# Exact statistics with help from VectorE, and a bias added in PSUM: a recurrent scan beside a GpSimd chain

## The chip, the cores and the metric

The kernel runs on one core of a Trainium2 chip. The metric is the device time in microseconds of one execution, as the median of several runs. One engine each does matrix products (TensorE, PE in the rows), elementwise work and reductions (VectorE, DVE), activations (ScalarE, ACT) and general work (GpSimd, POOL); SyncE (SP) issues the DMAs. They run on their own and meet at semaphores.

## The reference

The input x has 64 sequences of 64 tokens with 128 channels. Four residual blocks follow each other: `x = x + block(layernorm(x))`. The change lies in the first, an attention decoder that steps through the 64 tokens:

```python
def _layernorm(x, eps=1e-05):
    m = mean(x); v = var(x)
    return (x - m) / sqrt(v + eps)
def step(carry, x):                      # x: one token, normalised
    h, stopped = carry
    stop = logical_or(stopped, mean(x) == 0)
    logits = concatenate([x, h]) @ W_attn.T + b_attn
    aw = softmax(logits)
    applied = aw @ enc
    comb = relu(concatenate([x, applied]) @ W_comb.T + b_comb)
    h_new = tanh(comb @ W_ih.T + b_ih + h @ W_hh.T + b_hh)
    out = h_new @ W_out.T + b_out
    out = where(stop, 0, out)
    h = where(stop, h, h_new)
```

The condition `mean(x) == 0` is on the normalised token: it is true only where the rounded quotients sum to exactly zero. The kernel therefore computes those quotients a second time, exactly as rounded, only to get the stop flags. The other blocks (a mixture of 16 experts, slot attention with three iterations, a mixture of 8 experts) aren't touched.

## The kernel before

The 4096 tokens lie in 32 tiles of 128 tokens (two sequences a tile), in 8 groups of four tiles. The program is a list of instructions for each engine, written by hand, with semaphores named by S("..."). Phases end at `phase_end`: each engine drains, adds to a counter and waits until all four have done so.

**Preparation.** VectorE takes statistics of X in four chunks (`stats`), ScalarE takes the roots (sdx), VectorE inverts them (rsx) and normalises (`normalise`, L1454). TensorE transposes the normalised tiles (`turn_x`, L1635) and ScalarE keeps them in two forms (`keep_x`, L1570 and L1572); VectorE makes low parts (`low_x`, L1461). The encoder rows are folded with half of W_comb: `fold(n)` multiplies a group of ctxT by the scaled WcaT into one of banks 4 to 6 (L1646), over two matmuls with one row of weights that put b_comb there first (L1642). The bank is then read by ScalarE (`ew_high`, L1578) and by VectorE (`ew_low`, L1465), which give the fp16 parts of the folded matrix; `fold(n)` waits for `ew_low(n - 3)`. A scale per row (srow, irow, L1490 to L1494) keeps them in range. Last come the attention logits of x (XL, L1669 on TensorE, L1519 on VectorE). `scan_begin` joins TensorE, VectorE and ScalarE.

**Scan.** The batch is split in two halves of 32, and `pair(a, ta_, b, tb_, end, begin)` interleaves the end of one half's step with the begin of the other's. On each engine a loop of 63 turns holds two pairs. On VectorE a pair has, in this order: the inverse of the softmax sum (L1527), the sum of the attended parts and the relu (L1530, L1531, L1533), the weights in two parts (L1537, L1538), the row maximum of the logits (L1541), and the low part of h (L1545).

**Exact statistics.** GpSimd runs beside the scan, from `scan_begun` on: the mean in the reference's order of additions, the centred rows `cen` (L1331), the variance, the root by a power and two corrections each with an inverse by a power (L1363, L1365), the inverse root by a power (L1374), then a loop over 32 tiles (L1388 to L1402) that corrects the quotient of each element, and sums over the quotients (L1406 to L1414). The loop's first three operations split `cen` in a high and a low part by Veltkamp's product with 4097. At `quotients_summed` (L1415) VectorE takes the flags (L1556), TensorE adds them up along the tokens (L1721) and VectorE turns the counts into `keep` (L1558). GpSimd then makes three bf16 parts of b_out (L1419 to L1427), and the phase ends. The next phase begins with L803 on ScalarE, L981 and L985 on TensorE and SP's load of weights (L1232).

Of the kernel before, what the change touches and what calls it, by code (L numbers as in the profile page):

```python
# [48 lines left out]
VELTKAMP = 4097.0  # L49
XHAT_BOUND = 12.0  # L50
# [48 lines left out]
def program(nc, d, out):  # L99
    ctx = ExitStack()  # L100
    with ctx:
# [25 lines left out]
        xhat = R23[:, 0:NT * C].rearrange("p (j c) -> p j c", j=NT)  # L127
        xhT = R45[:, 0:NT * C].rearrange("p (t b) -> p t b", t=NS)
# [64 lines left out]
        ctxmax, scol, b_cs, splitter = (sb(n, [P, 1]) for n in ("ctxmax", "scol", "b_cs", "splitter"))  # L193
# [7 lines left out]
        brow2 = sb("brow2", [1, 2, C], F16)  # L201
        ones1 = sb("ones1", [1, P], F16)
# [9 lines left out]
        ch = ring[1][0][:, 0:C]  # L212
        absw, mB, srow, irow = (ring[2][0][:, i * C:(i + 1) * C] for i in range(4))
        onesM, absx = (ring[2][1][:, i * C:(i + 1) * C] for i in range(2))
        brow = ring[2][1][0:1, 2 * C:3 * C]
# [1034 lines left out]
        psL = [bank[g][0:BG, 0:NS] for g in range(2)]  # L1250
        psT = [bank[2 + g][:, 0:BG] for g in range(2)]
# [21 lines left out]
        def _(pool):  # L1273
# [23 lines left out]
            own(pool.memset(splitter[:], VELTKAMP))  # L1297
# [12 lines left out]
            ptt, pts = pool.tensor_tensor, pool.tensor_scalar  # L1310
            pool.wait_ge(S("scan_begun"), 3)
# [20 lines left out]
            own.sync()  # L1332

# [50 lines left out]
            with pool.Fori(0, NT) as j:  # L1384
                own.loop(j, 15)
                c, q = one(cen, j), one(xhat, j)
# [16 lines left out]
                own.end(NT, 15)  # L1403
# [13 lines left out]
            pool.wait_ge(s_w, 16 * 7)  # L1417
            only = [ident[:, k:k + 1].to_broadcast([P, C]) for k in range(3)]
            own(pool.tensor_copy(bout3[:], ROW["b_out"]))  # L1419
            own(ptt(cl, ROW["b_out"], bout3[:], ALU.subtract))  # L1420
            own(ptt(pr2, bout3[:], only[0], ALU.mult))
            own(pool.tensor_copy(bout3[:], cl))
            own(ptt(er, cl, bout3[:], ALU.subtract))
            own(ptt(pr, bout3[:], only[1], ALU.mult))
            own(ptt(pr2, pr2, pr, ALU.add))
            own(ptt(er, er, only[2], ALU.mult))
            own(ptt(bout3[:], pr2, er, ALU.add))  # L1427
# [5 lines left out]
        def _(dve):  # L1433
# [45 lines left out]
            own.do(dve.memset(ones1[:], 1.0))  # L1479
# [3 lines left out]
            own(stt(absx, ident[:], b_cs[:], absx, ALU.mult, ALU.add))  # L1483
# [4 lines left out]
            normalise(3)  # L1488
# [6 lines left out]
            own.do(tt(W["WcaT"], W["WcaT"], irow, ALU.mult))  # L1495
# [14 lines left out]
            for n in range(3):  # L1510
                low_x(n + 3)
                ew_low(n)
            low_x(6)
            low_x(7)
            for n in range(3, NG):
                ew_low(n)
            for n in range(NG):
                dve.wait_ge(S("xl_ready"), n + 1)
                tt(XL[0:NB, n * 8:(n + 1) * 8, :], bank[n % 4][0:NB, :].rearrange("b (t l) -> b t l", l=NS),  # L1519
                   battn[:].unsqueeze(1).to_broadcast([NB, 8, NS]), ALU.add).then_inc(S("xl_taken"), 1)  # L1520
            scan_begin(dve)


            def pair(a, ta_, b, tb_, end, begin):
                if b is not None:
                    dve.wait_ge(S(f"exp_ready{b}"), tb_ + 1)
                    dve.reciprocal(rsum[b][:], esum[b][:]).then_inc(S(f"sum_inverted{b}"), 1)  # L1527
                if end:
                    dve.wait_ge(S(f"attended{a}"), ta_)
                    own(dve.tensor_reduce(psS[a], psC[a].rearrange("p (b k) -> p b k", k=2), AX_X, ALU.add))  # L1530
                    tsc(comb16[a][:, 0], psS[a], 0.0, None, ALU.max).then_inc(S(f"comb_ready{a}"), 1)  # L1531
                    dve.wait_ge(S(f"comb_ready{a}"), ta_ * 2 - 1)
                    stt(comb16[a][:, 1], psS[a], 0.0, comb16[a][:, 0], ALU.max, ALU.subtract)\  # L1533
                        .then_inc(S(f"comb_ready{a}"), 1)
                if b is not None:
                    dve.wait_ge(S(f"turned{b}"), tb_ + 1)
# [11 lines left out]
            with dve.Fori(1, NS) as t:  # L1548
                own.loop(t - 1, 4)
                pair(0, t, 1, t - 1, True, True)  # L1550
                pair(1, t, 0, t, True, True)
                own.end(NS - 1, 4)
# [11 lines left out]
        def _(act):  # L1564
# [61 lines left out]
        def _(pe):  # L1626
# [11 lines left out]
            def fold(n):  # L1638
                if n >= 3:
                    pe.wait_ge(S("ew_taken"), n - 2)  # L1640
                for k in range(2):
                    mm(bank[4 + n % 3][:], ones1[:], brow2[:, k:k + 1].to_broadcast([1, TPG, C]), start=(k == 0),  # L1642
                       stop=False, skip_group_check=True)
                for q in range(TPG):
                    j = n * TPG + q
                    last = mm(bank[4 + n % 3][:, q * C:(q + 1) * C], ctxT[:, j * P:(j + 1) * P], W["WcaT"],  # L1646
                              start=False, stop=True, skip_group_check=True)
                last.then_inc(S("ew_ready"), 1)
# [3 lines left out]
            pe.transpose(bank[7][0:1, 2 * C:3 * C], COL["b_comb"], ident[:])  # L1652
# [124 lines left out]
```

## Time and profile before

| | us |
|---|---|
| median of 3 runs (1220.32 to 1221.79) | 1220.85 |
| the profiled execution | 1220.83 |
| its span, first to last instruction | 1219.1 |
| TensorE busy | 976.5 (80%) |
| VectorE busy | 765.0 (63%) |
| ScalarE busy | 587.7 (48%) |
| GpSimd busy | 554.0 (45%) |

The span is what the profile shows from the first to the last instruction; the execution's time has 1.7 us more around it. A busy share is an average over phases with different limits, so the stages have to be read one by one. In the page's 40 slices TensorE is at 9 tenths from slice 3 on, at the lower of its clocks, drops to 1 and 3 tenths in slices 14 and 15, and is busy at the full clock in the last ten.

### The profile page before, as it was taken

How to read it: one execution, taken by the hardware profiler on the slowest of the kernel's cores; microseconds unless marked ns; L12 is line 12 of the kernel's file. 1: busy time of each engine (PE TensorE's matmuls, PEld its weight loads, DVE VectorE, ACT ScalarE, POOL GpSimd, SP SyncE). 2: the span in 40 equal slices, each digit the busy share in tenths (PEclk: the TensorE clock that was granted, in tenths of full speed). 3: DMA queues.
4: the chain of work that ended last, by engine and by line, in shares of the span. 5: the costliest groups of instructions: out<-in, count | busy, mean ns of one | idle time of the engine just before them, and what ended most of it. 6: DMA issues, size and time to landing. Idle time of an engine off the chain costs nothing.

```text
span 1219.1 us, 33650 instructions
## 1 busy us (share of the span) xinstructions
PE 976.5 (80%) x10748; PEld 767.8 (63%) x10748; DVE 765.0 (63%) x3138; ACT 587.7 (48%) x1766; POOL 554.0 (45%) x1099
## 2 busy tenths in 40 slices
PE   2989999999999913867772766657678999999998
PEld 1677777777777713743561544445466888888887
DVE  7555555555555502478779999989965555555555
ACT  5534444444444402525666878888772222222222
POOL 2079877777777764302238485674880000000000
PEclk9965555555555555559896887878758999999999
DMA  4000000000000001010400000000000000000000
GB/s 181 1 1 0 0 0 0 0 0 0 0 0 0 0 1 52 0 70 2 173 1 1 2 1 1 1 1 2 1 0 1 9 9 9 0 9 9 9 9 9
DMA packets 3880, 17.16 MB, mean 14 GB/s; under 512 B 1009, under 2 KB 1137, under 8 KB 3057
## 3 DMA queue, kind: packets, MB, share of 16 engines
q1 hardware_dynamic: 3824, 16.52, 3.5%
q8 instruction: 23, 0.38, 0.1%
q14 instruction: 33, 0.26, 0.1%
HBM read 14.42 MB, written 2.10 MB: 14 GB/s over the span
## 4 chain that ended last, share of the span: by engine, by line
PE 29%; DVE 14%; POOL 6%; ACT 3%; issue 3%; ACTq 0%; DVEq 0%; POOLq 0%; PEldq 0%
PE bank L1205 15%; PE bank L1198 9%; DVE bn L447 2%; DVE R L728 2%; POOL rs L460 1%; POOL rs L503 1%; DVE mv L451 1%; POOL ring L512 1%; DVE ring L716 1%; PE bank L1156 1%; DVE ring L601 1%; POOL ve L459 1%; PE bank L1169 1%; POOL nm L458 1%; PE bank L1125 1%
## 5 line engine op out<-in xcount | busy, mean ns | idle before, releaser
L971 ACT ACTIVATE ring<-bank 128x512 f32<-128x512 f32 x128 | 76.6, 598 | 218.4 <-PE bank L1205 212.0
L1205 PE MATMUL bank<-zT_high_,weights_halves 128*128 x512 | 166.2, 406 | 6.5 <-DVEq L314 3.3
L1680 PEld LDWEIGHTS bank<-awb,W1B 128*128 128x128 f16 x4096 | 119.0, 104 | 22.3 <-issue 21.5
L790 DVE TENSOR_TENSOR ring<-ring,bank 128x512 f32<-128x512 f32 x128 | 88.1, 688 | 70.9 <-PE bank L1205 57.3
L1680 PE MATMUL bank<-awb,W1B 128*128 128x4 f16 x4096 | 129.6, 167 | 0.4 <-DVE awb L1538 0.4
L1198 PEld LDWEIGHTS bank<-W1B,ring 128*128 128x128 f32 x1024 | 123.0, 192 | 4.7
L1198 PE MATMUL bank<-W1B,ring 128*128 128x128 f32 x1024 | 123.3, 275 | 0.0
L778 DVE SCALAR_TENSOR_TENSOR X<-bank,R,X 128x128 f32 x256 | 72.1, 344 | 64.0 <-PE bank L1198 64.0
L1205 PEld LDWEIGHTS bank<-zT_high_,weights_halves 128*128 128x128 f32 x512 | 93.1, 191 | 24.7 <-issue 7.2
L1205 PE MATMUL bank<-zT_low,weights_halves 128*128 x256 | 102.1, 399 | 0.0
L1616 ACT ACTIVATE h<-bank,b_h 128x32 f32<-128x32 f32 x128 | 36.7, 287 | 111.1 <-PE bank L1698 111.1
L1541 DVE TENSOR_REDUCE nmax<-bank 32x1 f32<-32x64 f32 x128 | 27.2, 212 | 79.6 <-PE bank L1704 79.6
L503 POOL TENSOR_TENSOR rs<-ve,mhalf 128x4 f32<-128x4 f32 x64 | 72.1, 1127 | 5.3
L1690 PE MATMUL bank<-odd_even,weight 32*64 32x32 f32 x512 | 54.2, 292 | 19.3 <-ACT weight L1612 1.6
L1169 PE MATMUL bank<-wsq,ring 128*128 128x128 f32 x192 | 35.6, 342 | 42.0 <-ACT ring L942 42.0
L1125 PE MATMUL bank<-ident,ring 128*128 128x128 f32 x224 | 44.9, 335 | 27.0 <-ACT ring L919 24.6
L1690 PEld LDWEIGHTS bank<-odd_even,weight 32*64 32x64 f32 x512 | 40.7, 199 | 36.0 <-issue 34.2
L1125 PEld LDWEIGHTS bank<-ident,ring 128*128 128x128 f32 x224 | 33.2, 174 | 47.3 <-ACT ring L919 26.9
L919 ACT ACTIVATE ring<-R,rs 128x128 f32<-128x128 f32 x192 | 61.3, 402 | 2.5 <-POOL rs L503 2.4
L447 DVE BATCH_NORM_STATS2 bn<-R 128x6 f32<-128x128 f32 x288 | 61.9, 277 | 0.8
L1169 PEld LDWEIGHTS bank<-wsq,ring 128*128 128x128 f32 x192 | 30.0, 238 | 47.7 <-ACT ring L942 47.2
L1609 ACT ACTIVATE bank<-bank,nmax 32x64 f32<-32x64 f32 x128 | 34.3, 268 | 48.5 <-DVE nmax L1541 48.5
(380 smaller groups left out, 2397.6 us busy)
## 6 DMA issues: line engine op xcount, KB each, us to landing
X<-x_dram SPq DMA_DIRECT2D x4, 512.0 KB, 5.8
R<-ctxT_dram SPq DMA_DIRECT2D x1, 2048.0 KB, 12.4
R<-ctx_tok_dram SPq DMA_DIRECT2D x1, 2048.0 KB, 7.6
R<-condb_dram SPq DMA_DIRECT2D x1, 2048.0 KB, 7.8
W1B<-wgu_dram SPq DMA_DIRECT2D x1, 2048.0 KB, 12.3
out_dram<-X SPq DMA_DIRECT2D x8, 256.0 KB, 2.0
W1B<-wgf_dram SPq DMA_DIRECT2D x1, 1024.0 KB, 4.8
W1B<-wdn_dram SPq DMA_DIRECT2D x1, 1024.0 KB, 14.9
```

The source lines that it names most:

```text
L447: own.do(dve.bn_stats(bn6[w][u][:, q], one(src, n * TPG + q)))
L503: root = pool.tensor_tensor(rs[0][u][:], ve[0][u][:], mhalf[:], ALU.pow)
L778: own.do(stt(one(X, j), bank[6 + e % 2][:, q * C:(q + 1) * C], one(cw, j)[:, e:e + 1], one(X, j), ALU.mult, ALU.add))
L790: tt(ring[2 + f][e % 2][:], ring[f][e % 2][:], bank[2 + f][:], ALU.mult).then_inc(S("prod"), 1)
L919: last = act.activation(dst, src, ACT.Copy, scale=rs[0][u][:, q:q + 1])
L971: act.activation(ring[f][e % 2][:], bank[f][:], ACT.Silu).then_inc(S("ffn_silu"), 1)
L1125: last = pe.transpose(bank[u][:, q * C:(q + 1) * C], src, ident[:])
L1169: last = mm(bank[4 + u][:, q * C:(q + 1) * C], ring[2][u][:, q * C:(q + 1) * C], W["w2"], start=True, stop=True)
L1198: last = mm(bank[6 + e % 2][:, q * C:(q + 1) * C], ring[2 + f][e % 2][:, q * C:(q + 1) * C], wdn[:, e * FC + f, :], start=(f == 0), stop=( ...
L1205: last = mm(ps, wgu2[w_][:, e, at:at + P], zT2[z_][:, ds(n * 512, 512)], start=(i == 0), stop=(i == 2))
L1680: last = mm(psC[g][:, 4 * p:4 * p + 4], EWp[i][:, g * (BG // 2) + p, :], awb[g][:, 2 * p:2 * p + 2, :].rearrange("p b k -> p (b k)"), star ...
L1690: last = mm(psT[b][i * NS:(i + 1) * NS], weight[b][:], odd_even[:, i], start=True, stop=True)
```

## The change

Four things change.

- GpSimd's loop over the tiles no longer splits the centred rows. VectorE makes the high part, with a bitwise and of `cen` and a mask of the upper 20 bits, one tile in each of 32 turns of its scan loop (turns 10 to 41), into `cen_high`, behind the weights' second part and ahead of the row maximum. The mask lies in PSUM, bank 0, and is written ahead of the scan. VectorE's loop of 63 turns becomes three loops; GpSimd waits for `high_split` in each of its turns.
- The root and its inverse start from sdx and rsx of the preparation instead of three powers on GpSimd. The inverse of the last root stays a power.
- GpSimd makes the parts of b_out ahead of the scan.
- b_comb no longer comes in by two matmuls for each group. TensorE spreads it over 128 rows once, VectorE scales it (`brows`) and adds it to each folded group in its bank (`ew_bias`), and ScalarE waits for that. `normalise(3)` stands behind the row scales.

```diff
+        cen_high = R23[:, NT * C:].rearrange("p (j c) -> p j c", j=NT)
+        mask = bank[0][:, P:2 * P]
@@ GpSimd, ahead of the scan: the nine operations on b_out, moved here from behind quotients_summed
+            pool.wait_ge(s_w, 16 * 7)
+            own(pool.tensor_copy(bout3[:], ROW["b_out"]))
...
@@ GpSimd, beside the scan
             own.sync()
+            pool.nop().then_inc(S("centred"), 1)
-            own(ptt(std, var, half[:], ALU.pow))
+            own(pool.tensor_copy(std, sdx[:]))
             for _ in range(2):
-                own(ptt(inv, std, minus1[:], ALU.pow))
...
-                own(ptt(ta, ta, inv, ALU.mult))
+                own(ptt(ta, ta, rsx[:], ALU.mult))
@@ the loop over the tiles
-                own.apart(ptt(cl, c, splitter[:].to_broadcast([P, C]), ALU.mult))
-                own.apart(ptt(pr, cl, c, ALU.subtract))
-                own.apart(ptt(ch, cl, pr, ALU.subtract))
+                wait_apart(pool, S("high_split"), j + 1)
                 own.apart(ptt(cl, c, ch, ALU.subtract))
@@ VectorE, preparation
+            def ew_bias(n):
+                dve.wait_ge(S("ew_ready"), n + 1)
+                ps = bank[4 + n % 3][:].rearrange("p (j c) -> p j c", j=TPG)
+                tt(ps, ps, beside(brows), ALU.add).then_inc(S("ew_biased"), 1)
+            own(tsc(bdiag, ident[:], COL["b_comb"], None, ALU.mult))
             stats(3)
-            normalise(3)
             dve.wait_ge(S("pe_prepared"), 1)
...
-            own(tt(brow, bank[7][0:1, 2 * C:3 * C], irow[0:1], ALU.mult))
-            own(dve.tensor_copy(brow2[:, 0], brow))
-            tt(brow2[:, 1], brow, brow2[:, 0], ALU.subtract).then_inc(S("dve_prepared"), 1)
+            own.do(tt(brows, bank[7][:, 2 * C:3 * C], irow, ALU.mult))
+            normalise(3)
...
+            ew_bias(0)
+            for n in range(NG):
+                if n + 3 < NG:
+                    low_x(n + 3)
+                if n + 1 < NG:
+                    ew_bias(n + 1)
                 ew_low(n)
...
+            dve.wait_ge(S("xl_taken"), NG)
+            tsc(mask.bitcast(U32), ident[:].bitcast(U32), 0, HIGH12, ALU.bitwise_and, ALU.bitwise_or)
+                .then_inc(S("mask_made"), 1)
             scan_begin(dve)
@@ VectorE, pair(), ahead of the row maximum
+                if tile is not None:
+                    tt(one(cen_high, tile).bitcast(U32), one(cen, tile).bitcast(U32), mask.bitcast(U32),
+                       ALU.bitwise_and).then_inc(S("high_split"), 1)
@@ VectorE, the loops
+            for first, last, split in ((1, SPLIT, False), (SPLIT, SPLIT + NT, True), (SPLIT + NT, NS, False)):
+                if split:
+                    dve.wait_ge(S("mask_made"), 1)
+                    dve.wait_ge(S("centred"), 1)
+                with dve.Fori(first, last) as t:
...
@@ ScalarE, ew_high
-                act.wait_ge(S("ew_ready"), n + 1)
+                act.wait_ge(S("ew_biased"), n + 1)
@@ TensorE
-                for k in range(2):
-                    mm(bank[4 + n % 3][:], ones1[:], brow2[:, k:k + 1].to_broadcast([1, TPG, C]), start=(k == 0),
-                       stop=False, skip_group_check=True)
...
-            pe.transpose(bank[7][0:1, 2 * C:3 * C], COL["b_comb"], ident[:])
+            mm(bank[7][:, 2 * C:3 * C], onesM, bdiag, start=True, stop=True)
```

## Rows read from the trace of the kernel before

**Rows 1.** Busy time by stage: us of stretch, busy of each engine, clock, DMA.
```profile
69.00:433.30 364.30, 340.26 (x6650) 258.20 (x6650) 195.85 (x1022) 176.69 (x769) 287.78 (x666) 0.51 0.00 0
433.30:472.00 38.70, 0.64 (x2) 0.50 (x2) 0.37 (x2) 0.00 (x0) 22.98 (x50) 0.50 0.00 0
472.00:1219.10 747.10, 592.58 (x3850) 477.85 (x3850) 523.83 (x1962) 378.57 (x966) 232.83 (x354) 0.85 0.04 15
```
**Rows 2.** The waits: who waited for whom, us in total, times, longest.
```profile
DVE tok L1556 <- POOLq L1415: 35.3, 1, 35.3
...
POOL a L1317 <- DVEq L284: 27.8, 1, 27.8
```
**Rows 3.** Timeline (start, us, engine, line, work, idle before), end of the scan.
```profile
432.32 0.24 PE L1698 MATMUL bank<-comb,WihT_parts 128*128 128x32 f16 x2
...
432.95 0.31 ACT L1619 ACTIVATE R<-bank,b_h 128x32 f32<-128x32 f32 x1
```
**Rows 4.** Timeline, from the flags to the next phase.
```profile
467.60 0.18 DVE L1556 TENSOR_SCALAR tok<-tok 128x32 f32<-128x32 f32 x1 [35.34 <-POOLq L1415]
467.69 0.29 POOL L1419 CAST bout<-rows 128x128 bf16<-128x128 f32 x1 [0.17 <-POOL tok L1414]
...
468.51 0.19 DVE L1558 TENSOR_SCALAR tok<-bank 128x32 f32<-128x32 f32 x1 [0.73 <-PE bank L1721]
...
471.95 0.33 SPq L1232 DMA_DIRECT2D W1B<-wgf_dram  x1
```
**Rows 5.** Timeline of GpSimd, two of the four powers.
```profile
125.00 5.46 POOL L1363 TENSOR_TENSOR tok<-tok,half 128x32 f32<-128x32 f32 x1
130.54 5.43 POOL L1365 TENSOR_TENSOR tok<-tok,minus 128x32 f32<-128x32 f32 x1
```
**Rows 6.** Timeline of GpSimd, heads of two loop turns.
```profile
165.90 0.40 POOL L1388 TENSOR_TENSOR ring<-R,splitter 128x128 f32<-128x128 f32 x1 [0.27 <-POOL tok L1381]
...
167.66 0.46 POOL L1391 TENSOR_TENSOR ring<-R,ring 128x128 f32<-128x128 f32 x1
...
174.37 0.40 POOL L1388 TENSOR_TENSOR ring<-R,splitter 128x128 f32<-128x128 f32 x1 [0.50 <-POOL R L1402]
```
**Rows 7.** Timeline of VectorE, one half step of the scan.
```profile
106.09 0.21 DVE L1541 TENSOR_REDUCE nmax<-bank 32x1 f32<-32x64 f32 x1 [0.63 <-PE bank L1704]
...
106.23 0.41 DVE L1545 TENSOR_TENSOR h<-h 128x32 f16<-128x32 f32 x1
...
108.92 0.21 DVE L1541 TENSOR_REDUCE nmax<-bank 32x1 f32<-32x64 f32 x1 [0.63 <-PE bank L1704]
```
**Rows 8.** Timeline of the preparation, TensorE, VectorE and ScalarE.
```profile
30.94 2.14 PE L1635 MATMUL bank<-ident,R 128*128 128x128 f32 x8 [2.83 <-DVE R L1454]
...
31.82 0.28 DVE L1490 TENSOR_SCALAR ring<-bank 128x128 f32<-128x128 f32 x1
...
33.77 0.29 DVE L1495 TENSOR_TENSOR wsq<-wsq,ring 128x128 f32<-128x128 f32 x1
...
35.83 2.08 PE L1646 MATMUL bank<-wsq,R 128*128 128x128 f32 x8
...
41.02 1.03 PE L1642 MATMUL bank<-brow,ones 1*128 1x512 f16 x2
...
41.98 2.08 PE L1646 MATMUL bank<-wsq,R 128*128 128x128 f32 x8
42.05 2.45 ACT L1570 ACTIVATE R<-bank 128x512 f16<-128x512 f32 x1
42.21 0.69 DVE L1465 TENSOR_TENSOR W1B<-bank,W1B 128x512 f16<-128x512 f32 x1 [1.66 <-ACT W1B L1578]
...
45.14 0.65 ACT L1578 ACTIVATE W1B<-bank 128x512 f16<-128x512 f32 x1
...
58.82 9.29 PE L1669 MATMUL bank<-wat,R 128*64 128x64 f32 x128
```
**Rows 9.** Busy time by stretch, L1669 alone: TensorE, its loads, clock, DMA.
```profile
58.80:60.70 1.90, 1.88 (x18) 1.88 (x19) 1.00 0.00 0
```

More of the change, by code:

```diff
@@ L49 @@
 VELTKAMP = 4097.0
+SPLIT = 10
 XHAT_BOUND = 12.0
@@ L192, in program @@
         sdx, rsx = sb("sdx", [P, NT]), sb("rsx", [P, NT])
-        ctxmax, scol, b_cs, splitter = (sb(n, [P, 1]) for n in ("ctxmax", "scol", "b_cs", "splitter"))
+        ctxmax, scol, b_cs = (sb(n, [P, 1]) for n in ("ctxmax", "scol", "b_cs"))
         h = [sb(f"h{g}", [P, BG]) for g in range(2)]
@@ L200, in program @@
         comb16 = [sb(f"comb16{g}", [P, 2, BG], F16) for g in range(2)]
-        brow2 = sb("brow2", [1, 2, C], F16)
-        ones1 = sb("ones1", [1, P], F16)
         comb = [sb(f"comb{g}", [P, BG]) for g in range(2)]
@@ L211, in program @@
         cl, er, pr, pr2 = (ring[0][i // 2][:, i % 2 * C:(i % 2 + 1) * C] for i in range(4))
-        ch = ring[1][0][:, 0:C]
         absw, mB, srow, irow = (ring[2][0][:, i * C:(i + 1) * C] for i in range(4))
         onesM, absx = (ring[2][1][:, i * C:(i + 1) * C] for i in range(2))
-        brow = ring[2][1][0:1, 2 * C:3 * C]
+        bdiag, brows = (ring[2][1][:, i * C:(i + 1) * C] for i in (2, 3))
         gw1, gwq, gwv, wq_rows = (a16[:].rearrange("p j i -> p (j i)")[:, i * C:(i + 1) * C] for i in range(4))
@@ L1296, in _ @@
             own(pool.memset(minus1[:], -1.0))
-            own(pool.memset(splitter[:], VELTKAMP))
             own(pool.memset(ones3[:], 1.0))
@@ L1310, in _ @@
             ptt, pts = pool.tensor_tensor, pool.tensor_scalar
+            pool.wait_ge(s_w, 16 * 7)
+            only = [ident[:, k:k + 1].to_broadcast([P, C]) for k in range(3)]
+            own(pool.tensor_copy(bout3[:], ROW["b_out"]))
+            own(ptt(cl, ROW["b_out"], bout3[:], ALU.subtract))
+            own(ptt(pr2, bout3[:], only[0], ALU.mult))
+            own(pool.tensor_copy(bout3[:], cl))
+            own(ptt(er, cl, bout3[:], ALU.subtract))
+            own(ptt(pr, bout3[:], only[1], ALU.mult))
+            own(ptt(pr2, pr2, pr, ALU.add))
+            own(ptt(er, er, only[2], ALU.mult))
+            own(ptt(bout3[:], pr2, er, ALU.add))
             pool.wait_ge(S("scan_begun"), 3)
@@ L1384, in _ @@
             with pool.Fori(0, NT) as j:
-                own.loop(j, 15)
-                c, q = one(cen, j), one(xhat, j)
+                own.loop(j, 12)
+                c, ch, q = one(cen, j), one(cen_high, j), one(xhat, j)
                 rh_, rl_, rlo_ = (v[:, ds(j, 1)].to_broadcast([P, C]) for v in (rh, rl, rlo))
-                own.apart(ptt(cl, c, splitter[:].to_broadcast([P, C]), ALU.mult))
-                own.apart(ptt(pr, cl, c, ALU.subtract))
-                own.apart(ptt(ch, cl, pr, ALU.subtract))
+                wait_apart(pool, S("high_split"), j + 1)
                 own.apart(ptt(cl, c, ch, ALU.subtract))
@@ L1402, in _ @@
                 own.apart(ptt(c, q, er, ALU.add))
-                own.end(NT, 15)
+                own.end(NT, 12)
             c4 = cen.rearrange("p j (k i) -> p i j k", k=4)
@@ L1415, in _ @@
             pool.nop().then_inc(S("quotients_summed"), 1)
[L1417 to L1427, printed above, removed]
             phase_end(pool, 2)
@@ L1478, in _ @@
             own.do(dve.memset(onesM, 1.0))
-            own.do(dve.memset(ones1[:], 1.0))
             own(tsc(absx.bitcast(U32), W["WcxT"].bitcast(U32), MAGNITUDE, None, ALU.bitwise_and))
@@ L1482, in _ @@
             own(tsc(b_cs[:].bitcast(U32), COL["b_comb"].bitcast(U32), MAGNITUDE, None, ALU.bitwise_and))
-            own(stt(absx, ident[:], b_cs[:], absx, ALU.mult, ALU.add))
+            own.do(stt(absx, ident[:], b_cs[:], absx, ALU.mult, ALU.add))
+            own(tsc(bdiag, ident[:], COL["b_comb"], None, ALU.mult))
             dve.wait_ge(s_ctx, 16)
@@ L1494, in _ @@
             own(dve.reciprocal(irow, srow))
-            own.do(tt(W["WcaT"], W["WcaT"], irow, ALU.mult))
-            own(tt(brow, bank[7][0:1, 2 * C:3 * C], irow[0:1], ALU.mult))
-            own(dve.tensor_copy(brow2[:, 0], brow))
-            tt(brow2[:, 1], brow, brow2[:, 0], ALU.subtract).then_inc(S("dve_prepared"), 1)
+            tt(W["WcaT"], W["WcaT"], irow, ALU.mult).then_inc(S("dve_prepared"), 1)
+            own.do(tt(brows, bank[7][:, 2 * C:3 * C], irow, ALU.mult))
+            normalise(3)
             own(tt(W["WcxT"], W["WcxT"], irow, ALU.mult))
@@ L1509, in _ @@
             own.sync()
[L1510 to L1515, printed above, removed]
+            ew_bias(0)
[4 more added lines that the diff above has]
+                    ew_bias(n + 1)
                 ew_low(n)
@@ L1520, in _, with pair @@
                    battn[:].unsqueeze(1).to_broadcast([NB, 8, NS]), ALU.add).then_inc(S("xl_taken"), 1)
+            dve.wait_ge(S("xl_taken"), NG)
+            tsc(mask.bitcast(U32), ident[:].bitcast(U32), 0, HIGH12, ALU.bitwise_and, ALU.bitwise_or)                .then_inc(S("mask_made"), 1)
             scan_begin(dve)
-            def pair(a, ta_, b, tb_, end, begin):
+            def pair(a, ta_, b, tb_, end, begin, tile=None):
                 if b is not None:
@@ L1547, in _ @@
             pair(1, 0, 0, 0, False, True)
[L1548 to L1552, printed above, removed]
+            for first, last, split in ((1, SPLIT, False), (SPLIT, SPLIT + NT, True), (SPLIT + NT, NS, False)):
[3 more added lines that the diff above has]
+                with dve.Fori(first, last) as t:
+                    own.loop(t - first, 4)
+                    pair(0, t, 1, t - 1, True, True)
+                    pair(1, t, 0, t, True, True, t - SPLIT if split else None)
+                    own.end(last - first, 4)
             pair(0, NS, 1, NS - 1, True, False)
@@ L1646, in fold @@
                     last = mm(bank[4 + n % 3][:, q * C:(q + 1) * C], ctxT[:, j * P:(j + 1) * P], W["WcaT"],
-                              start=False, stop=True, skip_group_check=True)
+                              start=True, stop=True)
                 last.then_inc(S("ew_ready"), 1)
```

## The prediction

> **What bounds the kernel now.** I read the busy time by stage first. It cuts the execution into a preparation (0 to 69 us), the recurrent scan (69 to 433.3), a stretch of 38.7 us with almost nothing on TensorE, VectorE and ScalarE while GpSimd is busy for 23, and the rest, 747 us [rows 1]. The waits name that stretch: VectorE stands 35.3 us before the stop flags (L1556), and what releases it is GpSimd's signal at L1415 [rows 2]. The scan is over with TensorE's L1698 at 432.56 and ScalarE's L1619 at 433.26 [rows 3]; the flags come at 467.60, TensorE and VectorE are through with them at 468.70, GpSimd then spends its time from 467.69 on the parts of b_out, and the next phase opens at 471.95, where SP issues its load [rows 4]. So two chains run side by side from 69 us: the scan, and GpSimd's exact statistics, and the second is late by 38 us. Inside the scan the bound is latency: the row maxima of two successive half steps (L1541) stand 2.83 us apart (108.92 - 106.09), with 0.63 us of VectorE idle before each [rows 7].
>
> **GpSimd's chain.** (a) Three of four powers go: one is 5.54 us from start to start [rows 5]. The square root becomes a copy of what the preparation left, about 0.3; the two inverses become a read of rsx, at nothing. Saved: 3 x 5.54 - 0.3 = 16.3. (b) The loop over 32 tiles loses its first three operations. A turn is 174.37 - 165.90 = 8.47; L1388 to L1391 is 1.76 of it [rows 6]. It gains a wait for VectorE's high part. No such wait is in the loop now; between nothing and 0.5 us (the idle at the head of a turn, 0.50 [rows 6]) I take 0.15. A turn comes to 6.86, 32 of them save 51.5 (40 to 56). (c) The parts of b_out move ahead of the scan: 471.9 - 467.69 = 4.2 [rows 4]. There GpSimd stands for 27.8 us until the scan begins [rows 2]; without that cover the cost would be the same 4.2. Sum 72, so GpSimd would be through at about 400 even without an earlier start, 33 us before the scan. Its chain leaves the path, and what is late next is the scan. The high part of tile j is made in turn 10 + j, one in two half steps (5.66 us), from about 69 + 10 x 5.66 = 126 us on; GpSimd asks for the first at about 165.9 - 16.3 = 150 and then for one in 6.9 us, so it doesn't wait for VectorE; both move ahead together with the start of the scan.
>
> **What then ends the phase.** ScalarE at 433.26; the flags can go as soon as VectorE is free, but TensorE takes them only behind L1698, at 432.6. From the end of VectorE's flags (467.78) to the end of L1558 (468.70) is 0.9, so 433.5; add 0.1 for the phase's hand-over and the next phase opens at 433.6 in place of 471.95 [rows 3, 4]. **Gain 38.3.** Everything behind waits for that hand-over alone, SP's loads included, and moves with it: taken as 747 us, unchanged [rows 1].
>
> **The mask in the scan.** One 128x128 operation on VectorE in 32 of 63 turns, one operand in PSUM, queued behind L1538 and ahead of the maximum L1541, for which ScalarE's exponential and so the whole chain wait. No row shows it. From the nearest: 0.29 us for a 128x128 tensor_tensor (L1495), 0.69 for four times the columns with a PSUM operand (L1465) as the upper end [rows 8]. VectorE's idle at that place is 0.63 [rows 7], so 0.29 fits with 0.3 to spare for the computed addresses; at 0.69 the maximum is late by 0.1, 3 us in all. I take nothing. VectorE's loop is cut in three, with two more loop heads; between nothing and the 0.5 of GpSimd's loop head each [rows 6] I take 0.2 together. Where GpSimd reads at the same time, an operation with two SBUF inputs is stretched: L1545 takes 0.41 in one half step [rows 7], where L1558, as wide but with one input, takes 0.19 [rows 4]. The Trainium skill, page "SBUF — State Buffer", section "Who interferes with whom", has it that a VectorE instruction with two SBUF inputs contends with a GpSimd instruction that reads SBUF, and one with at most one SBUF input doesn't; by that rule the mask in PSUM costs its own length only. The trace agrees for L1545, and cannot show the other half.
>
> **The preparation.** The two bias matmuls of a group go: 41.98 - 41.02 = 0.96 each of 8 groups, 7.7 us of TensorE; a fold alone stays 2.0 [rows 8]. Two things give part of it back. First, normalise(3) now stands behind the row scales. They take from 31.82 to 34.06, with the wider product of the bias 2.4; so the last x transposes, which end at 33.08, end at about 35.4, and the first fold starts there instead of 35.83 [rows 8]: 0.45 gained where 0.96 was removed. Second, a bank of the three now passes VectorE (add, 0.69), ScalarE (high) and VectorE (low, 0.69) before it is free, and on ScalarE the high parts of groups 1 and 2 stand behind keep_x(6) and keep_x(7), 3.1 us each (42.05 to 45.14) [rows 8]. Followed group by group: folds 0 to 3 start at 35.4, 37.6 (a transpose lies between), 39.65, 41.65; VectorE, through with x and the scale of WihT at 38.2, adds group 0's bias by 38.95, ScalarE has its high part at 39.6, and after group 1's bias VectorE frees the bank at 41.1; ScalarE gives group 1's high part at 43.2 and group 2's at 46.8, the banks are free at 44.0 and 47.5, so fold 4 starts at 44.0 and fold 5 at 47.6; then VectorE, with three 0.7 operations in a group, paces 6 and 7 at 49.65 and 51.7. The attention logits' matmuls (L1669) start at 53.9 instead of 58.82 [rows 8]: 4.9 gained; between 0 (all of it given back) and 6.8 (TensorE never waits). Behind them stand the mask's own write (0.3) ahead of the scan and one uncertain thing, the clock: L1669 began with 18 instructions in 1.9 us, at which rate its 128 would take 13.5; they took 9.29, so the rate rose on the way, though the granted clock reads 1.00 from the start [rows 8, 9]. I put 0.5 for a later rise. **Gain 4.1.**
>
> **Sum.** 38.3 + 4.1 - 0.2 = 42.2. The profiled execution took 1220.83 (span 1219.1 and 1.7 around it), the median is 1220.85; so 1178.6, I say 1178.7.
>
> **The rivals.** *The mask delays the maximum* (13%). For it: the maximum is on the chain, and computed addresses come on top of 0.29. Against it: 0.63 of idle at that very place, in both half steps [rows 7]. Price: a delay of 0.2 in 32 turns is 6.4 us, 1185; the range of this case is 1181 to 1190. *GpSimd still ends last* (6%). It needs a loop turn that hardly shrinks: from 6.86 up by 33/32 = 1.0, so above 7.9. At an unchanged 8.47 it would end at 471.9 - 16.3 - 4.2 - 4.1 = 447.3 against the scan's 429.5, 18 us lost, 1196.5. For it speaks only that two engines now shake hands every tile. *The preparation gains nothing* (7%). Gaps in the fold stage leave TensorE at the lower of its clocks (1.2 GHz) for all of L1669: by [rows 9] L1669 takes 13.5 us, not 9.3; +4.2, 1182.9. The Trainium skill, page "TensorE: Matmul & The Clock Gate", section "What's actually happening", says the throttled clock is the default and activity releases it, which speaks against a stage that is less dense than before; the trace shows the rate rise inside L1669, where TensorE works without a gap. *Slower than before* (2%). One mechanism: the mask operation stalls in each of its 32 turns, on TensorE's writes to the same bank 0 or on GpSimd. It decides from 42.2/32 = 1.3 us of delay on, that is an operation of about 1.9 us; at 2.5 us the time would be 1220.8 + 32 x (2.5 - 0.63) - 42 = 1238. No 128x128 row here comes near: GpSimd's are 0.46 at most, and the stretched L1545 is 0.41 [rows 6, 7]. *It doesn't do what it says*: the roots of the preparation may leave the statistics less exact, which moves no time. My forecast has 72%.
>
> **How the numbers follow.** About 0.2% (2.4 us) is what can be told from no change. The forecast's own range is 1175 to 1183: below by a fold stage without waits (2) and a luckier clock (1 to 2), above by no gain in the fold stage. Taking in the mask's delay to 0.35 us a turn, 1174 to 1189 leaves out the GpSimd case, the slower one and bits of the others. Every case but the last is faster by more than 0.2%: faster 0.96, within 0.02, slower 0.02.
>
> **What would show it.** Right: the wait at L1556 of the new file is gone, the phase opens within 1 us of ScalarE's last tanh, near 429.5; four powers become one; GpSimd's loop turn is about 6.9 and its sums end near 396; the maxima in turns with the mask still stand 2.83 apart, with about 0.3 idle; L1669's group starts near 54. Wrong: half steps over 2.83 in the middle loop; GpSimd waiting on the high part; a fold stage that ends near 58; a rest that is not 747 us.

## The result and the profile after

The changed kernel takes 1174.16 us (median of 4, 1172.38 to 1175.54) against 1220.76 (4 runs, 1220.32 to 1221.79) in the same session: ratio 0.9616, 95% interval 0.9600 to 0.9633. The forecast was 1178.7: the direction and most of the size came as said (42.2 us forecast), and 4.5 us more went than that. The profiled execution took 1172.38, span 1170.7, 48.4 less than the span before.

Busy time by stage of the kernel after, cut at the start of the scan and at SP's load that opens the next phase (length, busy time of PE, PEld, DVE, ACT, POOL, granted clock, DMA share, GB/s), to be laid beside [rows 1]:

```profile
0.00:59.90 59.90, 29.10 (x232) 25.21 (x232) 48.86 (x159) 32.27 (x32) 14.61 (x38) 0.94 0.25 93
59.90:424.40 364.50, 341.03 (x6652) 258.49 (x6652) 206.87 (x1056) 177.41 (x769) 249.69 (x608) 0.50 0.00 0
424.40:1170.70 746.30, 589.76 (x3850) 476.94 (x3850) 523.68 (x1962) 378.72 (x966) 232.75 (x354) 0.85 0.04 15
```

The stretch of 38.7 us in which GpSimd worked alone is gone. The scan is as long as it was, with the mask in it, and GpSimd's busy time beside it is 249.7 in place of 287.8. Against the stages before: the preparation 9.0 shorter (68.94 to 59.90), the stretch between scan and phase 38.5 shorter, the rest 0.8 shorter. Together 48.4.

The end of the scan and what follows, timeline of the kernel after (start, us, engine, line, work, and in brackets the idle time before and its releaser), to be laid beside [rows 3, 4]:

```profile
423.22 0.17 DVE L1565 TENSOR_SCALAR tok<-tok 128x32 f32<-128x32 f32 x1
423.36 0.24 PE L1704 MATMUL bank<-comb,WihT_parts 128*128 128x32 f16 x2
...
423.99 0.32 ACT L1628 ACTIVATE R<-bank,b_h 128x32 f32<-128x32 f32 x1
424.12 0.19 DVE L1567 TENSOR_SCALAR tok<-bank 128x32 f32<-128x32 f32 x1 [0.72 <-PE bank L1727]
424.38 0.33 SPq L1231 DMA_DIRECT2D W1B<-wgf_dram  x1
```

VectorE makes the flags (L1565) without any idle ahead of them, where it stood 35.3 us [rows 2]. The load goes out 0.07 after ScalarE's last tanh and VectorE's L1567, which end together at 424.31.

GpSimd's timeline: the root is a copy (L1374), one power is left (L1384), and the heads of two successive loop turns stand 333.85 - 326.98 = 6.87 apart, where they stood 8.47 [rows 5, 6]:

```profile
116.18 0.21 POOL L1374 COPY tok<-sdx 128x32 f32<-128x32 f32 x1
...
128.42 5.47 POOL L1384 TENSOR_TENSOR tok<-tok,minus 128x32 f32<-128x32 f32 x1
...
326.98 0.45 POOL L1399 TENSOR_TENSOR ring<-R 128x128 f32 x1 [0.65 <-POOL R L1410]
...
333.85 0.46 POOL L1399 TENSOR_TENSOR ring<-R 128x128 f32 x1 [0.65 <-POOL R L1410]
```

All 31 steps from one head to the next are 6.87 to 6.92, so no turn waited for the high part. GpSimd's last sum ends at 391.7, 33 us ahead of the scan's end. It is now the engine that waits longest at this place, by the waits of the kernel after:

```profile
POOL nm L457 <- DVE mv L450: 77.7, 17, 38.5
```

VectorE in the scan, a half step with the mask and the one behind it, for [rows 7]:

```profile
119.10 0.29 DVE L1542 TENSOR_TENSOR R<-R,bank 128x128 uint32 x1
119.75 0.21 DVE L1546 TENSOR_REDUCE nmax<-bank 32x1 f32<-32x64 f32 x1 [0.36 <-PE bank L1710]
...
122.57 0.21 DVE L1546 TENSOR_REDUCE nmax<-bank 32x1 f32<-32x64 f32 x1 [0.62 <-PE bank L1710]
```

The mask takes 0.29 and leaves 0.36 of the idle; the maxima are 2.82 apart. What remains is the preparation. TensorE there, for [rows 8]; L1652 are the folds, L1675 the attention logits' matmuls:

```profile
34.78 1.58 PE L1652 MATMUL bank<-wsq,R 128*128 128x128 f32 x8
...
36.31 1.95 PE L1652 MATMUL bank<-wsq,R 128*128 128x128 f32 x16
...
39.51 1.16 PE L1652 MATMUL bank<-wsq,R 128*128 128x128 f32 x8 [1.24 <-DVE W1B L1467]
42.65 2.05 PE L1652 MATMUL bank<-wsq,R 128*128 128x128 f32 x8 [1.99 <-DVE W1B L1467]
46.28 4.85 PE L1652 MATMUL bank<-wsq,R 128*128 128x128 f32 x24 [1.58 <-DVE W1B L1467]
51.06 7.68 PE L1675 MATMUL bank<-wat,R 128*64 128x64 f32 x128
```

Two folds (16 instructions) take 1.95 where one took 2.08 [rows 8]; the fold at 42.65, after 2 us of idle, takes the old time again, and L1675 runs from its first instruction at 7.68 / 128 = 0.060 each, where its predecessor began at 1.9 / 18 = 0.106 [rows 9] and took 9.29. The busy time by stretch of the kernel after has the granted clock (seventh column) go down and come back: between 40.7 and 51.1 part of the time is at the lower level, 1.2 GHz, and behind it L1675 has the upper one, 2.4 GHz:

```profile
40.70:44.70 4.00, 2.05 (x8) 1.76 (x8) 1.97 (x4) 4.00 (x4) 3.32 (x8) 0.75 0.00 0
44.70:51.10 6.40, 4.78 (x26) 4.41 (x25) 5.51 (x9) 2.87 (x6) 0.00 (x0) 0.62 0.01 3
51.10:58.80 7.70, 7.64 (x129) 7.50 (x128) 6.59 (x12) 1.04 (x4) 0.00 (x0) 1.00 0.01 2
```

So the surprise seems to sit in the folds' clock, and most experiments are about it. The theory: the one-row bias matmuls held TensorE at its lower level until inside the logits, and taking them away lets it rise in the first folds. The rival: the time is their own 0.96 a group and a better overlap.

### The profile page after: what moved, and what is told of

Its sections match the earlier page's. It is cut to its first block, busy times and chain, and to the rows that moved or that the text cites. A ratio compares the mean times of both kernels' runs of the same rounds, so it can differ in the third digit from the quotient of the medians.

```text
span 1170.7 us, 33469 instructions
## 1 busy us (share of the span) xinstructions
PE 959.9 (82%) x10733; PEld 760.6 (65%) x10733; DVE 779.4 (67%) x3177; ACT 588.4 (50%) x1766; POOL 497.0 (42%) x1000
## 4 chain that ended last, share of the span: by engine, by line
PE 30%; DVE 14%; POOL 7%; ACT 4%; issue 3%; ACTq 0%; DVEq 0%; POOLq 0%; PEldq 0%
PE bank L1204 15%; PE bank L1197 10%; DVE bn L446 2%; DVE R L727 2%; POOL rs L459 2%; POOL rs L502 1%; DVE mv L450 1%; POOL ring L511 1%; DVE ring L715 1%; PE bank L1155 1%; DVE ring L600 1%; POOL ve L458 1%; PE bank L1168 1%; POOL nm L457 1%; PE bank L1124 1%
## 5 line engine op out<-in xcount | busy, mean ns | idle before, releaser
L1696 PEld LDWEIGHTS bank<-odd_even,weight 32*64 32x64 f32 x512 | 40.7, 200 | 36.3 <-issue 34.4
L1168 PEld LDWEIGHTS bank<-wsq,ring 128*128 128x128 f32 x192 | 29.4, 234 | 48.1 <-ACT ring L941 47.6
## 6 DMA issues: line engine op xcount, KB each, us to landing
W1B<-wdn_dram SPq DMA_DIRECT2D x1, 1024.0 KB, 15.3
```

The costliest lines, as they stand in the source:

```text
L1168: last = mm(bank[4 + u][:, q * C:(q + 1) * C], ring[2][u][:, q * C:(q + 1) * C], W["w2"], start=True, stop=True)
L1696: last = mm(psT[b][i * NS:(i + 1) * NS], weight[b][:], odd_even[:, i], start=True, stop=True)
```

## The experiments

Each ran against the kernel before on the same chip. Over all kernels the rest behind the phase's opening, the same code in all, took 744.7 to 749.5 us, so differences of 1 to 2 us in medians are not read; where a stage decides, its start in the trace is given. Such a start has a spread of its own. The kernel after, e9 and e10 share one order of work in the preparation, and their scans begin at 59.90, 60.83 and 60.71; with the preparation of the kernel before (68.94), up to the mask's write, e4, e5 and e6 give 68.21, 68.99 and 69.13. Differences up to 0.9 us between two single traces are therefore not read either.

**e1, only the bias matmuls gone.** From the kernel before; b_comb is left out of the result.

```diff
-                for k in range(2):
-                    mm(bank[4 + n % 3][:], ones1[:], brow2[:, k:k + 1].to_broadcast([1, TPG, C]), start=(k == 0), ...
```

> The kernel before with one edit: the two one-row bias matmuls of each fold are left out (b_comb is left out of the result). Clock theory: in the kernel before they hold TensorE at its lower clock (1.2 GHz) through the folds; without them the clock rises during the first folds, several of the eight folds take about 1.0 us instead of 2.05, L1669 runs at the higher rate from its start (7.7 us, not 9.3), and the scan begins 9 to 12 us earlier than at 68.9: about 1210. Length theory: only the matmuls' own 0.96 us a group go, each fold stays at 2.05, L1669 at 9.3, the scan begins 7.7 earlier: 1213. GpSimd's chain still ends last by 38 us in both.

Measured 1212.64, ratio 0.9933 (0.9917 to 0.9950). The scan begins at 59.80 and the next phase opens at 462.92, both 9.0 to 9.1 earlier than before. TensorE in the preparation of e1:

```profile
34.72 2.08 PE L1643 MATMUL bank<-wsq,R 128*128 128x128 f32 x8 [1.79 <-DVE brow L1498]
...
36.80 3.51 PE L1643 MATMUL bank<-wsq,R 128*128 128x128 f32 x24
...
51.07 7.90 PE L1666 MATMUL bank<-wat,R 128*64 128x64 f32 x128
59.80 0.30 PE L1699 MATMUL bank<-R,ident 128*32 128x64 f32 x2 [0.82 <-DVEq L284]
```

Three folds in 3.51, where each took 2.08: the rate doubles inside the second one. The time alone, 1212.64, is nearer to the 1213 of the length theory than to the 1210 of the clock theory; the folds and the scan's start decide, since under the length theory each fold would still take 2.05. This one edit has the whole preparation gain of the change; how it comes about is open until the next three.

**e2 and e7, two matmuls put back ahead of each fold of the kernel after.** Their result is overwritten by the fold. e2 has weights of one row, as before the change; e7 has weights of 128 rows. Type and count of columns are the same. The operation that fills the added tiles delays the last transposes by 0.3 to 0.4.

```diff
+                for k in range(2):
e2: +                mm(bank[4 + n % 3][:], ones1[:], brow2[:, k:k + 1].to_broadcast([1, TPG, C]), start=True, stop=True)
e7: +                mm(bank[4 + n % 3][:], full16[:], full16[:].unsqueeze(1).to_broadcast([P, TPG, C]), start=True, stop=True)
```

> The changed kernel with two one-row fp16 matmuls (weights of one partition, 512 columns) put back ahead of each fold; the fold overwrites them. Clock theory: TensorE falls back to its lower clock for the folds and the start of the logits' matmuls; folds take 2.05 us, the logits' matmuls 9 us or more, the scan begins at 65 to 67 instead of 59.9: 1179 to 1181. Length theory (the matmuls cost their own length and no more): folds as in the changed kernel, TensorE has about 5 us of waits in the stage that take up part of the 7.7, the scan begins at 62 to 64: 1176 to 1178.

> As the run with the one-row matmuls put back, but with weights of 128 partitions and real data, the same 512 columns. Clock theory (what holds the clock down is that one row does too little work, not the order of the instructions): the clock rises in the first folds and stays, two such matmuls take 0.45 us, folds 1.0, the scan begins at 60 to 62: 1174 to 1176. Length theory: the same as with one row, 1176 to 1178, or the same as each other.

Measured e2 1181.68, ratio 0.9677 (0.9661 to 0.9693); e7 1174.30, ratio 0.9618 (0.9602 to 0.9634), the time of the kernel after. TensorE in e2, one of eight equal groups and the logits:

```profile
50.40 1.03 PE L1655 MATMUL bank<-brow,ones 1*128 1x512 f16 x2
51.35 2.08 PE L1659 MATMUL bank<-wsq,R 128*128 128x128 f32 x8
...
59.29 8.53 PE L1682 MATMUL bank<-wat,R 128*64 128x64 f32 x128
68.98 0.30 PE L1715 MATMUL bank<-R,ident 128*32 128x64 f32 x2 [1.16 <-DVEq L285]
```

and in e7:

```profile
38.70 1.05 PE L1657 MATMUL bank<-wsq,R 128*128 128x128 f32 x8
39.59 0.59 PE L1653 MATMUL bank<-full 128*128 128x512 f16 x2
...
53.73 7.68 PE L1680 MATMUL bank<-wat,R 128*64 128x64 f32 x128
62.56 0.30 PE L1713 MATMUL bank<-R,ident 128*32 128x64 f32 x2 [1.15 <-DVEq L284]
```

With one row every fold takes 2.08 and the scan begins at 68.98, as it did before the change, 2 us later than the clock theory's 65 to 67; the length theory's 62 to 64 is out. With 128 rows both the folds and the added pair halve from the second fold on, except from 48.9 to 52.3, where the granted clock reads 0.50 and a fold takes 1.91. The columns that TensorE moves are the same, so the 6.4 between 68.98 and 62.56 are the clock's. The pairs cost 9.1 with one row and 2.7 with 128 against the 59.90 of the kernel after, 8.2 and 1.7 against e9's 60.83. The medians, 7.4 apart, agree; that of e7 doesn't show its 1.7 to 2.7.

**e11, the kernel before with its bias matmuls widened.** Weights of 128 rows of ones; rows 1 to 127 of what is moved are zero, so the sum is the old one.

```diff
-        brow2 = sb("brow2", [1, 2, C], F16)
-        ones1 = sb("ones1", [1, P], F16)
+        brow2 = sb("brow2", [P, 2, C], F16)
+        ones1 = sb("ones1", [P, P], F16)
...
+            own(dve.memset(brow2[:], 0.0))
...
-                    mm(bank[4 + n % 3][:], ones1[:], brow2[:, k:k + 1].to_broadcast([1, TPG, C]), start=(k == 0),
+                    mm(bank[4 + n % 3][:], ones1[:], brow2[:, k:k + 1].to_broadcast([P, TPG, C]), start=(k == 0),
```

> The kernel before with one edit: the two bias matmuls of a group have weights of 128 partitions (ones) and a moving tile whose rows 1 to 127 are zero, so they compute the same bias. By the clock theory with the rows as the cause, TensorE's clock rises in the folds as it did with the full matmuls put back: the scan begins at 61 to 64 instead of 68.9, 1213 to 1216. If zeros count as no work, as if the rows weren't there, the folds stay at 2.05 us and the time at 1220.5.

Measured 1212.29, ratio 0.9936 (0.9920 to 0.9953), what e1 gives and a little under the 1213 to 1216 expected. TensorE in e11:

```profile
35.36 1.04 PE L1643 MATMUL bank<-brow,ones 128*128 128x512 f16 x2 [1.79 <-DVE brow L1499]
...
42.02 0.59 PE L1643 MATMUL bank<-brow,ones 128*128 128x512 f16 x2
42.45 1.05 PE L1647 MATMUL bank<-wsq,R 128*128 128x128 f32 x8
...
61.02 0.30 PE L1703 MATMUL bank<-R,ident 128*32 128x64 f32 x2 [0.83 <-DVEq L284]
```

The bias still comes in through TensorE and the scan begins at 61.02: 7.9 of e1's 9.1 us are there without one matmul removed. The rival falls; what the pairs cost beside the clock is the small part, 1.2 here and at most 2.7 in e7. It is the form of the instruction (128 rows in use or one), not the data: zeros do. Whether the rows of the weights or those of the moved tile count wasn't separated, since both went from one to 128.

The other traces say the same. In all five kernels with one-row pairs (before, e2, e4, e5, e6) each of the eight folds takes 2.08, and in all eight without them (after, e1, e3, e7 to e11) the rate has doubled by the third.

**e3, the order of normalise(3) put back** in the kernel after, behind `stats(3)` as before.

```diff
             stats(3)
+            normalise(3)
             dve.wait_ge(S("pe_prepared"), 1)
...
-            normalise(3)
```

> The changed kernel with normalise(3) back ahead of the row scales (and the bias rows written just ahead of the scaled weights). Clock theory: the rise needs dense work on TensorE ahead of the folds, and the last transposes now stand 1.5 us away from them; the clock rises later than in the changed kernel, by up to 3 us, and the scan begins 0 to 3 us later, 1174 to 1177. Order theory (the moved normalise(3) is the delay that I charged it with): the first fold starts at about 34.9 as before, no gain or loss over 0.5 us, 1174.

Measured 1174.74, ratio 0.9621 (0.9605 to 0.9637): no difference in the time that can be told. In the trace the scan begins at 61.38, 1.5 later than in the kernel after, but only 0.6 to 0.7 later than in e9 and e10, whose order is that of the kernel after. That is within the spread, so a gain by the new order isn't shown.

**e4, e5, e6, pieces of the GpSimd part on the kernel before.** e5 has the high part on VectorE alone; e6 has the roots from the preparation and b_out ahead of the scan; e4 has all of it. The diffs are the hunks shown with the change.

```diff
e5, e4:
-                own.apart(ptt(cl, c, splitter[:].to_broadcast([P, C]), ALU.mult))
-                own.apart(ptt(pr, cl, c, ALU.subtract))
-                own.apart(ptt(ch, cl, pr, ALU.subtract))
+                wait_apart(pool, S("high_split"), j + 1)
e6, e4:
-            own(ptt(std, var, half[:], ALU.pow))
+            own(pool.tensor_copy(std, sdx[:]))
```

> The kernel before with the GpSimd part of the change alone (high part by VectorE, roots from the preparation, b_out's parts moved); bias matmuls and the order of normalise(3) as before. My theory: the scan begins 0.3 later than before (the mask's write), GpSimd is through 30 us before the scan, the next phase opens at about 433.9 instead of 471.95: 1182 to 1183. Rival (the mask or the split loops cost something in the scan): half steps over 2.83 us, more than 1184.

> The kernel before with the high part made by VectorE and nothing else. By the measured loop turn of 6.88 instead of 8.47 GpSimd's chain is 51 us shorter and would end at 421, ahead of the scan at 433.6; so this one edit gives all of the GpSimd part's gain, the same 1182 to 1183. If the parts add up, as a sum of savings would have it, it gives 51/72 of 38.3, 27 us: 1193.

> The kernel before with the roots taken from the preparation and b_out's parts moved, the loop over the tiles as before. GpSimd's chain is shorter by 16.3 + 4.2 = 20.5 us and still ends last: 1200 (1199 to 1201). If a power cost less than the 5.5 us its row shows (the engine's spans are rough), it would be nearer to 1215.

Measured e4 1183.18, ratio 0.9687 (0.9671 to 0.9703); e5 1183.33, 0.9689 (0.9671 to 0.9708); e6 1201.65, 0.9843 (0.9826 to 0.9859). SP's load that opens the next phase, in e5, e4 and e6:

```profile
433.65 0.33 SPq L1234 DMA_DIRECT2D W1B<-wgf_dram  x1
```
```profile
433.12 0.33 SPq L1234 DMA_DIRECT2D W1B<-wgf_dram  x1
```
```profile
453.53 0.33 SPq L1232 DMA_DIRECT2D W1B<-wgf_dram  x1
```

The split's move by itself reaches the scan's end (433.65 against the 433.6 of the forecast), and the other two edits, worth 18.4 by themselves (471.95 - 453.53), add nothing to it: e4 opens the phase 0.5 sooner, but its scan had begun 0.8 sooner (68.21 for 68.99). e6 gained 2.1 less than 16.3 + 4.2. Half of it is the part behind the flags: with b_out out of the way the exchange between the flags and the phase's opening, which lay beside b_out before, is in sight, and 1.2 us stay of 4.35 (452.35 to 453.53). The other half lies ahead of the flags, which come 15.3 earlier (452.35 for 467.60) and not 16.3; the first head of the loop was still 15.8 earlier (150.12 for 165.90):

```profile
452.35 0.18 DVE L1555 TENSOR_SCALAR tok<-tok 128x32 f32<-128x32 f32 x1 [19.69 <-POOLq L1425]
452.59 0.64 PE L1720 MATMUL bank<-tok,tri 128*128 128x32 f32 x2 [19.63 <-DVE tok L1555]
```

**e9, the mask operation three times a turn** in the kernel after, two of them into scratch.

```diff
+                    for i in range(2):
+                        own.do(tt(ring[4][i][:, 0:C].bitcast(U32), one(cen, tile).bitcast(U32), mask.bitcast(U32),
+                                  ALU.bitwise_and))
```

> The changed kernel with the mask operation done three times in each of the 32 turns (two into scratch). One takes 0.29 and leaves 0.36 us of idle ahead of the row maximum; each further one should take 0.2 to 0.29 of it. If the gap of 0.63 is all the cover there is and the maximum is on the chain, three operations overrun it by 0.1 to 0.3 us, and 32 turns are longer by 3 to 10 us in all: 1177 to 1184. If the maximum has slack of its own, no change: 1174.

Measured 1173.80, ratio 0.9619 (0.9603 to 0.9635): no slower. VectorE in e9:

```profile
119.71 0.20 DVE L1540 TENSOR_TENSOR awb<-bank,awb 128x32 f16<-128x32 f32 x1
119.83 0.49 DVE L1543 TENSOR_TENSOR ring<-R,bank 128x128 uint32<-128x128 uint32 x2
120.23 0.28 DVE L1545 TENSOR_TENSOR R<-R,bank 128x128 uint32 x1
120.53 0.21 DVE L1549 TENSOR_REDUCE nmax<-bank 32x1 f32<-32x64 f32 x1
```

The miss is in the length: started back to back they follow 0.20 apart, so three are through at 120.51, 0.68 after the first began, and not 3 x 0.29 = 0.87. The maximum stands 0.82 behind L1540's start, as in the kernel after (0.83), with no idle left. The slack at this place is what it was said to be, 0.63 to 0.65, and one mask uses less than half of it.

**e10, the mask in SBUF** in the kernel after.

```diff
-        mask = bank[0][:, P:2 * P]
+        mask = mask_sb[:]
```

> The changed kernel with the mask in SBUF instead of PSUM, so that VectorE's operation has two SBUF inputs. If such an operation is held while GpSimd reads SBUF, its rows are stretched from 0.29 to as much as 0.75 (GpSimd's operations take 0.46), those that reach over the 0.63 us gap delay the maximum by 0.1: mean row above 0.4, time 1174 to 1177. If not, rows of 0.29 and 1174.

Measured 1173.89, ratio 0.9618 (0.9602 to 0.9634). Groups by line within the scan, first of e10, then of the kernel after (busy us, mean ns, idle before):

```profile
L1543 DVE TENSOR_TENSOR R<-R,mask_sb 128x128 uint32 x32 | 10.9, 341 | 0.0
```
```profile
L1542 DVE TENSOR_TENSOR R<-R,bank 128x128 uint32 x32 | 9.2, 288 | 0.0
```

With both inputs in SBUF the operation is longer in the mean, 341 ns to 288, but not evenly: 23 of the 32 take 0.29 and 9 take 0.38 to 0.58, while in PSUM all 32 take 0.287 to 0.289. The time is the same, since even 0.58 fits in the 0.63. The expectation had a mean above 0.4 or no stretch at all; it came between. The Trainium skill, page "SBUF — State Buffer", section "Who interferes with whom", has it that such an operation contends with GpSimd's reads and one with a single SBUF input doesn't. The trace agrees with both halves: only with both inputs in SBUF are any of the 32 stretched. That the nine are those that met a read of GpSimd's was not looked at one by one.

**e8, a version that starts the scan sooner**, on the kernel after: ScalarE makes the high parts of groups 0 to 2 ahead of keep_x(6) and of 3 and 4 ahead of keep_x(7), GpSimd takes VectorE's low_x(3) to low_x(7), and the mask is written inside the logits' stage.

```diff
-            for n in range(2):
-                ew_high(n)
-                keep_x(n + 6)
-            for n in range(2, NG):
+            for n in range(3):
+                ew_high(n)
+            keep_x(6)
+            for n in range(3, 5):
+                ew_high(n)
+            keep_x(7)
+            for n in range(5, NG):
                 ew_high(n)
@@ VectorE: low_x(n + 3) goes from the loop; GpSimd, ahead of b_out:
+            for n in range(3, NG):
+                pool.wait_ge(S("xh_kept"), n + 1)
+                hi, lo = (xh16[:, :, n * 8:(n + 1) * 8, k] for k in range(2))
+                own.do(pool.tensor_tensor(lo, xhT[:, :, n * 8:(n + 1) * 8], hi, ALU.subtract))
```

> A version meant to beat the changed kernel: on ScalarE the high parts of groups 0 to 2 go ahead of keep_x(6) and those of 3 and 4 ahead of keep_x(7); the low parts of x for groups 3 to 7 go from VectorE to GpSimd, which idles there; the mask is written between two of VectorE's bias additions to the logits instead of behind the last. If the waits for a free bank (4.8 us of TensorE in the changed kernel) are what is left in the fold stage, the logits' matmuls start at about 48 instead of 51, the scan begins at 56 to 57 instead of 59.9: 1171. If the clock decides alone, the stage gets denser and gains as much again or nothing; if VectorE or ScalarE were the bound, under 1 us.

Measured 1169.63, ratio 0.9580 (0.9564 to 0.9596): faster than both kernels, by 4.5 us against the change. TensorE in its preparation:

```profile
42.36 1.16 PE L1660 MATMUL bank<-wsq,R 128*128 128x128 f32 x8 [0.19 <-DVE W1B L1472]
45.42 2.35 PE L1660 MATMUL bank<-wsq,R 128*128 128x128 f32 x16 [1.90 <-DVE W1B L1472]
48.38 7.68 PE L1683 MATMUL bank<-wat,R 128*64 128x64 f32 x128 [0.60 <-ACT R L1586]
56.88 0.30 PE L1716 MATMUL bank<-R,ident 128*32 128x64 f32 x2 [0.83 <-DVEq L283]
```

Its gaps are shorter (3.2 us for 4.8) and no fold falls back to 2.05. The logits start at 48.38 and the scan at 56.88, as expected, 3.0 earlier than in the kernel after; the remaining 1.5 are within what the rest varies by. Which of the three edits gives how much was not taken apart.

## Why the prediction was right, and where it was wrong

*GpSimd's chain and what then ends the phase: right.* A loop turn of 6.87 for 6.86, no wait for the high part, one power of 5.47 left, b_out ahead of the scan at no cost, sums that end at 391.7. The forecast of 396 for them stands higher by the preparation's miss. The gain of the stretch is 38.5 for 38.3, and e4 and e5, which leave the preparation alone, open the phase at 433.1 and 433.7 for 433.6. The working had GpSimd 33 us ahead of the scan's end, and 32.7 were measured. What it didn't say is that the 51.5 of the split alone are enough (e5, where GpSimd is through with b_out's parts at 421.4), so that the other two edits could have been left out.

*The mask in the scan: right, including the price of nothing.* 0.29 us, 0.36 of idle left; two more loop heads and the mask together show as 0.2 in the stage (364.5 for 364.3), which is no more than the stage differs by between kernels of this record (364.4 to 364.9 with the mask). The rival in which it delays the maximum fails by its own measure: with three of them nothing is late (e9).

*Rivals.* GpSimd still last: no, by 33 us. The preparation gains nothing because TensorE stays at 1.2 GHz: the opposite. Slower: no.

*The rest: right*, 746.3 for 747.

*The preparation: the removed length was there, the clock's share was not. The failed step is the term "Gain 4.1".* It measured 9.04, and by the starts of e9 and e10 8.1 to 8.2. Two parts of it failed, mostly by one reason. The sum took "a fold alone stays 2.0" for all eight; they take 1.58, then 1.95 for two, 1.16, 2.05, and 4.85 for the last three, so that L1675 starts at 51.06 for 53.9 (2.8 us). And it took the 9.29 of L1669 plus 0.5 for a later rise; it took 7.68, since the clock was up before it began (2.1 us). Together 4.9, which is 9.0 - 4.1. Not all of the 2.8 is the clock's: the first fold started at 34.78 for 35.4, 0.6 sooner, since the last transposes ended 1.9 us later than before and not 2.4. The two long gaps are at the folds where they were put, the fifth and the sixth, but 1.3 us sooner (44.0 and 47.6 forecast, 42.65 and 46.28 measured); in e9, where the first fold ran at the lower level, they end at 43.18 and 46.80. The working allowed a luckier clock 1 to 2 us; the change in the rate was worth about 4 (4.9 less 0.6).

The false premise is the reading of [rows 8, 9]: the folds' 2.08 was taken as the matmul's length, though L1669's first rows had just shown that TensorE was at 1.2 GHz there, and the change in the rate was looked for in gaps alone. The one-row instructions between the folds were costed by their own 0.96. By e11 and e7, where they have 128 rows, they cost 1.2 to 2.7 us; with one row they cost 9.1 (e1, e2). The other 6.4 (68.98 - 62.56) to 7.9 (68.94 - 61.02) is that, with them in the stream, the stage runs at the lower level although it is 100% busy. The rival of a preparation that gains nothing read the clock the wrong way round: it had the denser stage of the kernel before as the one that favours the upper level.

Beside this, luck had a small part: the profiled execution was the fastest of its four runs, 1.8 under the median. That is why the median misses the forecast by 4.5 and the profile by 6.2 (1178.6 - 1172.38), of which 4.9 are the preparation's, 0.8 the rest's and 0.5 the hand-over's and the scan's.

## What to carry to other kernels

Before a matmul's duration is carried into a changed kernel, see which level of the clock it was taken at, and what was beside it: a stage that is fully busy may still run at half rate, and an instruction that uses one row of the array can cost its neighbours far more than itself. Here a bias through one-row matmuls was cheaper with 128 rows, the others zero, or outside TensorE; try it where such matmuls stand between full ones. One trace of a stage whose clock moves is not enough to read a microsecond from. And where an engine ends late by D, sum the savings on it only up to D; one edit that covers D is enough.

## What the runs showed of the hardware

- TensorE's rate in a gapless stage depends on the rows in use. With one-row pairs between the folds, a fold takes 2.08 through 24 us of unbroken work (e2); with 128-row pairs the second one takes 1.05 (e7), and with zeros in 127 of the moved rows the third does (e11). How many rows are enough was not tried. The Trainium skill, page "TensorE: Matmul & The Clock Gate", section "What's actually happening", has activity release the clock. The traces agree where the matmuls use 128 rows; in e2, with one-row pairs between them, the engine is busy for 26.00 of 26.00 us and no rise comes.
- In e2 the column of the granted clock reads 1.00 over that whole stretch, in which the folds' durations are those of 1.2 GHz: in the kernel after the same fold takes 2.05 where the column reads 0.50 (from 43 us on), and there too the column reads 1.00 on both sides of the first rise, at about 36. Ahead of the first change that the profile records, the duration of a known instruction tells the level and the column doesn't. The stretches of e2:

```profile
34.00:60.00 26.00, 26.00 (x94) 16.78 (x93) 16.02 (x29) 12.49 (x13) 5.95 (x13) 1.00 0.00 1
```

- A gap does not tell by itself whether the rate falls: after 1.99 us of idle a fold takes 2.05 in the kernel after (42.65), 1.16 in e3 (43.25) and 1.16 in e9 (43.18). The preparation of e9 has the code of the kernel after, so the order of the work isn't what decides; what does isn't shown. TensorE of e3, then of e9:

```profile
40.10 1.16 PE L1652 MATMUL bank<-wsq,R 128*128 128x128 f32 x8 [0.51 <-DVE W1B L1467]
43.25 1.16 PE L1652 MATMUL bank<-wsq,R 128*128 128x128 f32 x8 [1.99 <-DVE W1B L1467]
```
```profile
43.18 1.16 PE L1655 MATMUL bank<-wsq,R 128*128 128x128 f32 x8 [1.99 <-DVE W1B L1467]
```

- VectorE's 128x128 operations of one kind started back to back follow 0.20 us apart, though a row by itself shows 0.28 to 0.29 (e9, one input in PSUM).
